# Four banks for turned scores, turned maxima among them, and other banks for last values and output products

## What was changed

Turned tiles go round four banks; the turned maxima take one place of that ring at two points (`MT_SLOTS`), so that a turned score there waits for the maxima's low part. The last tiles go round six banks in a new order. The first maxima's rows are issued by ScalarE's queue, the others still by SyncE's. The second half of the values is placed in another bank and read by VectorE before the low parts of queries and keys 2 and 3, and the first scores' banks and waits follow. Output products 1 to 3 of an element are lent `t_bank` and the first `s_bank`; the next element's first scores and turned probabilities wait until they are read. The rows of the second feed-forward product (`down`) get other banks.

```diff
+MT_SLOTS = (6, 6 + 4 * GH)
-PLACED = {..., "v1": (5, 6), ..., "down": (4, 3, 4, 1), "mt": (2,)}
-LENT = {("rope", 1): 3, ("rope", 2): 4, ("proj", 2): 4, ("proj", 3): 5, ("wo0", 2): 0, ("wo0", 3): 6}
+PLACED = {..., "v1": (5, 0), ..., "down": (4, 1, 2, 3), "mt": (2, 2, 3, 2)}
+LENT = {("rope", 1): 3, ("rope", 2): 4, ("wo1", 1): 3, ("wo1", 2): 4, ("wo1", 3): 5, ("proj", 2): 4, ("proj", 3): 5, ("wo0", 2): 0, ("wo0", 3): 6}
...
-        s_ring, t_ring = s_bank + m_bank[0:1], t_bank + m_bank[1:2]
-        first_ring = s_bank + m_bank[0:2] + t_bank
+        s_ring = s_bank + m_bank[0:1]
+        t_ring = t_bank[1:2] + m_bank[1:3] + t_bank[0:1]
+        last_ring = [s_bank[0], t_bank[0], s_bank[1], t_bank[1], m_bank[0], m_bank[1]]
+        first_ring = s_bank + [m_bank[1], m_bank[0]] + t_bank
...
+        def ring_slot(n):
+            return n + sum(n >= first for first in MT_SLOTS)
         def turned_bank(n):
             if n < WIDE_FROM:
-                return t_ring[n % 3]
-            return (t_ring + s_ring)[(n - WIDE_FROM) % 6]
+                return t_ring[ring_slot(n) % 4]
+            return last_ring[(n - WIDE_FROM) % 6]
...
+        def max_rows(eng, b, g, part):
+            eng.wait_ge((mrhi_ready, mrlo_ready)[part].sem, (mrhi_ready, mrlo_ready)[part].at(b, g + 1))
+            for par in range(2):
+                row = par * HALF + part
+                eng.dma_start(mrow[g % 2][row:row + 1, :, :]..., mr[par * 8:par * 8 + 8, part, :]...).then_inc(m_loaded[g % 2].sem, 16)
...
-                for g in range(NG):
-                    max_rows(b, g)
+                for g in range(1, NG):
+                    if g >= 2:
+                        sp.wait_ge(t_full.sem, t_full.at(b, L0T + 4 * GH * (g - 1)))
+                    for part in range(2):
+                        max_rows(sp, b, g, part)
...
                 max_high(0)
-                for t in range(TT):
+                max_rows(act, b, 0, 0)
+                half_tanh1(0)
+                max_rows(act, b, 0, 1)
+                for t in range(1, TT):
                     half_tanh1(t)
...
                 elif b:      # scores0 and turn_probs0, first two units
                     pe.wait_ge(p1_ready.sem, p1_ready.at(b, 0))
+                    pe.wait_ge(sg_step.sem, sg_step.at(b, 0))
...
                 def scores_first(m):
                     if m >= 6:
                         pe.wait_ge(mx1_done.sem, mx1_done.at(b, m - 5))
-                    elif m >= 3:
-                        pe.wait_ge(lo_ready.sem, lo_ready.at(b, (1, 3, 4)[m - 3]))
+                    elif m >= 4:
+                        pe.wait_ge(lo_ready.sem, lo_ready.at(b, m - 1))
+                    elif m == 3:
+                        pe.wait_ge(v1_ready.sem, v1_ready.at(b, 2))
                     elif m == 2:
-                        pe.wait_ge(xnT_ready.sem, xnT_ready.at(b, 2 * DC))
-                    else:
-                        pe.wait_ge(v1_ready.sem, v1_ready.at(b, m + 1))
+                        pe.wait_ge(lo_ready.sem, lo_ready.at(b, 1))
+                    elif m == 0:
+                        pe.wait_ge(v1_ready.sem, v1_ready.at(b, 1))
...
                 def turn_max(g):
                     misc_take(pe, b, ("mt", g))
+                    if g:
+                        pe.wait_ge(p1_ready.sem, p1_ready.at(b, (3, 19, 33)[g - 1]))
...
+                        slot = ring_slot(n) - 4      # scores_turned
                         if n >= WIDE_FROM + 6:
                             pe.wait_ge(p1_ready.sem, p1_ready.at(b, n - 5))
-                        elif n >= WIDE_FROM + 3:
-                            pe.wait_ge(mx1_done.sem, mx1_done.at(b, 4 * NH - 5 + n - WIDE_FROM))
-                        elif n >= 3:
-                            pe.wait_ge(p1_ready.sem, p1_ready.at(b, n - 2))
+                        elif n >= WIDE_FROM:
+                            k3, in_t = divmod(n - WIDE_FROM, 2)
+                            if in_t:
+                                pe.wait_ge(p1_ready.sem, p1_ready.at(b, WIDE_FROM - 2 + k3))
+                            else:
+                                pe.wait_ge(mx1_done.sem, mx1_done.at(b, 4 * NH - 2 + k3))
+                        elif slot < 0:
+                            pe.wait_ge(e_ready.sem, e_ready.at(b, n + 1))
+                        elif slot == MT_SLOTS[0]:
+                            pe.wait_ge(mrlo_ready.sem, mrlo_ready.at(b, 2))
+                        elif slot == MT_SLOTS[1] + 1:
+                            pe.wait_ge(mrlo_ready.sem, mrlo_ready.at(b, 3))
                         else:
-                            pe.wait_ge(e_ready.sem, e_ready.at(b, n + 2))
+                            earlier = slot - (slot > MT_SLOTS[0]) - (slot > MT_SLOTS[1] + 1)
+                            pe.wait_ge(p1_ready.sem, p1_ready.at(b, earlier + 1))
...
-                for j in range(4):
-                    low_part(j)
+                low_part(0)
+                low_part(1)
                 values1(1)
+                low_part(2)
+                low_part(3)
```

More of the change, by code:

```diff
@@ L87, in misc_order @@
     return order
-PLACED = {"xt": (2, 0), "xh": (3, 0), "qk": (1, 2, 3, 4), "v1": (5, 6), "dup": (2, 2, 2, 2, 3, 4, 2, 3), "down": (4, 3, 4, 1), "mt": (2,)}
-LENT = {("rope", 1): 3, ("rope", 2): 4, ("proj", 2): 4, ("proj", 3): 5, ("wo0", 2): 0, ("wo0", 3): 6}
+PLACED = {"xt": (2, 0), "xh": (3, 0), "qk": (1, 2, 3, 4), "v1": (5, 0), "dup": (2, 2, 2, 2, 3, 4, 2, 3), "down": (4, 1, 2, 3), "mt": (2, 2, 3, 2)}
+LENT = {("rope", 1): 3, ("rope", 2): 4, ("wo1", 1): 3, ("wo1", 2): 4, ("wo1", 3): 5, ("proj", 2): 4, ("proj", 3): 5, ("wo0", 2): 0, ("wo0", 3): 6}
 def misc_banks(order):
@@ L443, in deal @@
                         eng.dma_start(dst[rows, 2 * g:2 * g + 2, :].bitcast(F32), src).then_inc(dealt[g].sem, 16)
+        def max_rows(eng, b, g, part):
+            eng.wait_ge((mrhi_ready, mrlo_ready)[part].sem, (mrhi_ready, mrlo_ready)[part].at(b, g + 1))
+            for par in range(2):
+                row = par * HALF + part
+                eng.dma_start(mrow[g % 2][row:row + 1, :, :].bitcast(F32).rearrange("o h (t c) -> o (h t) c", c=P),
+                              mr[par * 8:par * 8 + 8, part, :].bitcast(F32)).then_inc(m_loaded[g % 2].sem, 16)
         @block.sync
@@ L476, in spill @@
                             sp.dma_start(rows[:, part, :], src[:, 1 - part, :]).then_inc(spilled[half].sem, 16)
[L478 to L488, removed]
             def store_values(b):
@@ L1142, in scores1 @@
                     hp, t, par = i // 8, i // 2 % 4, i % 2
-                    pe.wait_ge(mx1_done.sem, mx1_done.at(b, m - 2 if m >= FIRST + 3 else m - 3))
+                    pe.wait_ge(mx1_done.sem, mx1_done.at(b, m - 2 if m >= FIRST + 2 else m - 3))
                     rows = slice(par * HALF, (par + 1) * HALF)
@@ L1200, in down @@
                     misc_take(pe, b, name)
-                    if t == TT - 1:
+                    if t == 1:
                         pe.wait_ge(mx1_done.sem, mx1_done.at(b, FIRST))
```

## The computation

```python
xn = _layernorm(x)
s = _L0_attn_ref(xn, ...)            # 16 heads of 128, rotary, a window of 64 keys and 32 front keys
g = _silu(_L0_ffn_ref(xn, ...))      # ternary weights
x = x + s * g
xn = _layernorm(x)
# second attention: 16 heads of 16
Q, K, V = xn @ Wq + bq, xn @ Wk + bk, xn @ Wv + bv
scores = einsum('bhqd,bhkd->bhqk', q, k) / sqrt(16)
out = einsum('bhqk,bhkd->bhqd', softmax(scores), v)
s = out.transpose(0, 3, 2, 1).reshape(b, s, 256) @ Wo + bo
g = _silu(_L1_ffn_ref(xn, ...))      # 1024 wide, gelu
x = x + s * g
```

## Where the time went without the edit

| what | value |
|---|---|
| time, median of 3 runs | 891.53 us (890.85 to 893.26) |
| the profiled execution's own time | 894.08 us |
| its span | 892.3 us |
| TensorE matmuls busy | 802.5 us (90%) |
| VectorE busy | 625.3 us (70%) |
| ScalarE busy | 469.9 us (53%) |
| GpSimd busy | 305.6 us (34%) |
| mean granted TensorE clock | 0.954 |

### Profiler output for the unedited kernel

One profiled execution on the slowest core, in us unless ns is written; L12 is line 12 of the kernel. 1 busy time (PEld: TensorE's weight loads), 2 busy tenths in 40 slices (PEclk: granted clock), 3 DMA queues, 4 the chain that ended last, 5 costly groups with the idle time before them and its releaser, 6 DMA issues.

```text
span 892.3 us, 13263 instructions
## 1 busy us (share of the span) xinstructions
PE 802.5 (90%) x4608; PEld 489.2 (55%) x4608; DVE 625.3 (70%) x1655; ACT 469.9 (53%) x946; POOL 305.6 (34%) x260
## 2 busy tenths in 40 slices
PE   4787857999898999999898999999898999999896
PEld 2454536845334666765434766765434666765433
DVE  6969687675786567776886577776886577776772
ACT  3774545153576676233576576233576576233474
POOL 0847552030103788100202788100202788200201
PEclk9977887899899999999999999999999999999899
DMA  8231002049001211019101311019101310018200
GB/s 257 72 84 42 1 0 83 19 132 223 2 3 30 78 54 31 1 72 239 23 3 30 79 54 30 1 71 236 26 3 30 79 30 1 1 71 222 40 3 24
DMA packets 56818, 55.37 MB, mean 62 GB/s; under 512 B 14256, under 2 KB 43312, under 8 KB 56752
## 3 DMA queue, kind: packets, MB, share of 16 engines
q1 hardware_dynamic: 53024, 49.70, 20.0%
q10 hardware_dynamic: 3408, 3.78, 1.7%
q0 software_dynamic: 320, 1.05, 0.4%
HBM read 39.00 MB, written 15.24 MB: 61 GB/s over the span
## 4 chain that ended last, share of the span: by engine, by line
PE 61%; DVE 17%; issue 11%; ACT 6%; POOL 2%; DMA 2%; SPq 0%; POOLq 0%; ACTq 0%; DVEq 0%
PE bank L908 10%; PE bank L1017 6%; PE bank L1003 5%; PE bank L942 5%; PE bank L1192 5%; PE bank L1207 5%; PE bank L1119 4%; PE bank L1177 4%; PE bank L984 3%; PE bank L952 2%; PE bank L1145 2%; PE bank L1182 2%; POOL region L593 2%; DVE mx L1555 2%; ACT region L752 2%
## 5 line engine op out<-in xcount | busy, mean ns | idle before, releaser
L1555 DVE TENSOR_REDUCE mx<-bank 128x1 f32<-128x512 f32 x256 | 162.7, 683 | 40.0 <-PE bank L1145 33.4
L593 POOL TENSOR_TENSOR region<-region 128x512 f32<-128x512 f32 x80 | 105.7, 1322 | 177.1 <-DVE region L1377 172.4
L858 ACT ACTIVATE region<-bank 128x512 f32<-128x512 f32 x256 | 136.3, 597 | 54.1 <-PE bank L1182 50.1
L908 PE MATMUL bank<-xnT,wrope 128*128 128x512 f32 x320 | 149.9, 612 | 9.3 <-ACT region L735 7.7
L752 ACT ACTIVATE region<-region,nb 128x128 f32<-128x128 f32 x256 | 81.5, 390 | 91.0 <-DVE nb L1384 90.8
L908 PEld LDWEIGHTS bank<-xnT,wrope 128*128 128x128 f32 x320 | 59.4, 196 | 73.0 <-issue 68.4
L589 POOL TENSOR_TENSOR region<-region,sin_sb 128x512 f32<-128x512 f32 x60 | 82.0, 1367 | 44.6 <-ACT region L735 43.9
L1177 PE MATMUL bank<-Qp,Kp 64*128 64x512 f32 x256 | 77.3, 476 | 14.2 <-issue 7.3
L622 POOL TENSOR_TENSOR region<-region,bo_bc 128x256 f32<-128x256 f32 x16 | 11.7, 729 | 225.3 <-DVE region L1433 225.3
L733 ACT ACTIVATE region<-bank 64x512 f32<-64x512 f32 x80 | 47.5, 594 | 66.5 <-DVE region L1370 54.1
L1370 DVE TENSOR_TENSOR region<-bank,cos_sb 128x512 f32<-128x512 f32 x80 | 54.3, 686 | 37.3 <-PE bank L908 37.2
(11 more groups left out here) (142 smaller groups left out, 1388.9 us busy)
## 6 DMA issues: line engine op xcount, KB each, us to landing
wrope<-in_wrope SPq DMA_DIRECT2D x80, 128.0 KB, 2.2
scratch<-region SPq DMA_DIRECT2D x16, 512.0 KB, 5.2
Qp<-scratch SPq DMA_DIRECT2D x56, 128.0 KB, 3.6
Kp<-scratch SPq DMA_DIRECT2D x56, 128.0 KB, 3.8
scratch<-region SPq DMA_DIRECT2D x16, 256.0 KB, 5.8
X<-in_x SPq DMA_DIRECT2D x4, 512.0 KB, 4.1
out<-X SPq DMA_DIRECT2D x16, 128.0 KB, 2.1
VW<-v_rows SPq DMA_DIRECT2D x16, 102.0 KB, 2.9
```

What stands on the lines that cost most here:

```text
L593: nc.gpsimd.tensor_tensor(dst, dst, tiles(sw[:, r % 2, :], i), ALU.add)\
L858: nc.scalar.activation(P1[:, n % 8, :], turned_bank(n)[:, :], ACT.Exp, scale=SCALE1)\
L908: mm = nc.tensor.matmul(misc(b, name)[:, 0:width], lhs(c), xnT[:, c, :], start=(c == 0), stop=(c == DC - 1))
L1555: nc.vector.tensor_reduce(mx1[:, g % 2, column:column + 1], scores_bank(m)[:, :], AX.X, ALU.max)\
```

## Timing with the edit

Run time went down by 2.8%.

The changed kernel takes 867.06 us (median of four runs, 866.01 to 868.22), against 892.39 us for the kernel before in the same comparison (median of four, 890.85 to 894.29). The ratio is 0.9715, 95% interval 0.9689 to 0.9742: 25.3 us less. The profiled execution took 866.01 us, with a span of 864.2 us and a mean granted clock of 0.966; the one before had a span of 892.3 us and a clock of 0.954, so the two traces lie 28.1 us apart.

The account below looks back on a forecast made before the run. TensorE, 90% busy over the span, was taken to set the end. Gains of 12.5 + 9 + 1 = 22.5 us, with 2 us off for new collisions between banks, gave 871 us, range 861 to 881.

Parts of the forecast that it names:

- the hand-over between elements: Hand-over to the next element: output products in banks that come free earlier save about 4.2 us each, 12.5 us for three.
- the last element's output products: End of the last element: it has no rope products, so its output products gain nothing.
- The second attention: Second attention of the four elements: removing waits for maxima's rows and for exponentials gains 9 of 14.2 us.
- an unnamed wait of 7.3 us: Second attention: TensorE waits for first maxima's rows behind SyncE's other transfers, 7.3 us in four waits; ScalarE's queue removes that.
- a fourth bank for the turned scores: Second attention: one more bank removes 30 waits for an exponential, 6.9 us, with part given back to VectorE.
- premise that TensorE sets the end there: First attention stretch: TensorE, busy 27.25 of 30.10 us against 25.49 for VectorE and 19.92 for ScalarE, sets the end.
- the first scores: Start of an element's scores: they wait 3.9 us for the values; dealt rows come due soon behind, so 1 us gained.
- The 2 us set aside for new collisions: Whole kernel: 2 us taken off the summed gain for new collisions between banks.
- way to slower: Turned and next scores queue longer; 3 us a time, twice in four elements, products gaining nothing: about 900 us; slower 0.04.

## Review

### Why the prediction was right, and where its terms were off

871 us was forecast, with 861 to 881 as the range; 867.06 us was measured. Gains by stretch are read from the two traces, which lie 28.1 us apart.

**The main cause is the hand-over between elements: 14.1 us, half of the gain.** The prediction said that the output products wait for banks which ScalarE empties late, that TensorE then runs at a lower clock, and that other banks would save 4.2 us at each of three hand-overs (its two numbers, 2.5 us of waiting and half of 3.74, come to 4.4). Each fell from 13.39 to 8.67 us, so 4.7; the last element's output products gained nothing, as forecast. With only this part in the kernel before, all three took 8.67 us at clock 1.00 and the kernel took 880.66 us instead of 890.23, ratio 0.9892. Pause and clock can be told apart: three kernels with another part of the change alone, and so the old banks, had nine such hand-overs, seven of 11.7 us at clock 1.00 and two of about 13.3 us with a stretch at about 0.6. So ending the pause is worth 3.0 us, and the clock behind it 1.7 us where it falls. With the pause it fell at five of twelve hand-overs, without it at none of twelve. That it fell at all three in the trace before is 5.1 of the 14.1 us, and luck for the size forecast; in how many it falls in an execution without a trace is not known. The Trainium skill ("TensorE: Matmul & The Clock Gate", A second HAM failure mode: psum-queue depth-cycling) tells of a kernel whose clock goes up and down because short pauses come while it cycles through PSUM banks; the trace agrees, with 0.54 behind bank waits of 1.73 and 0.77 us.

**The second attention: 9 us counted, 10.2 measured; the total was right, its make-up less so.** The prediction read an unnamed wait of 7.3 us as the first maxima's rows, held up behind SyncE's transfers. That was right: with these rows alone on ScalarE's queue, the stretch to the first turned score fell to 16.2 us in every element, as it did in the changed kernel (8.0 us in all). The Trainium skill ("DMA: Bandwidth & Descriptors", Issuing engines are not separate DMA queues) says that issuing from several engines saves only sequencer time, usually small beside the transfer. Here that time included SyncE's other work: the first maxima's rows went out 6.9 us after their copy (416.05 to 422.97), and now 0.28 us after it.

The prediction also let a fourth bank for the turned scores remove 6.9 us of waits on exponentials, with part given back to VectorE. The waits went, but the two middle elements, at clock 1.00 before and after, gained nothing from the first turned score to the next element's first work (45.24 and 45.28 us before, 45.23 and 45.30 after). The 2.2 us that are measured lie in the first and last element, where the clock before was lower (0.93, against 1.00 and 0.97), so that the total came near 9 us is partly luck. Alone, the fourth bank took 0.7 us off such a stretch, and the earlier rows alone added 0.7. The prediction's premise that TensorE sets the end there, as it was busy for 27.25 of 30.10 us, does not hold in the changed kernel: with VectorE's maxima over half of the keys, the four stretches became 15.4 us shorter, and the time 848.74 us. So VectorE's maxima, and the banks that they empty, set the pace.

**The step that missed was the first scores**, the 16 score tiles that are computed before the dealt rows are there (queries and keys that transfers put in place). The prediction counted 1 us of the 3.9 us that they waited for the values, as dealt rows would come due soon behind. The traces show 2.95 us for the stretch of these scores, and no wait for dealt rows in the changed kernel. Beside the other parts, it is worth more still: the changed kernel without this part took 873.60 us, ratio 0.9805 against 0.9715, about 8 us by the ratios and 6.5 by the medians. Alone it was worth nothing that could be measured (0.9983, 0.9955 to 1.0011). In the second element SyncE then sent the first maxima's rows at nearly the same distance from the first scores, 27.6 us against 27.4, and TensorE waited there instead; over the four elements that wait grew from 7.3 to 8.6 us. The pause of 1.0 us in the first scores is also one behind which the clock can fall. With the pause, in elements 2 to 4 of five kernels, it fell in seven of fifteen cases; in three kernels without it, in none of nine. The first element is different: the clock fell there in seven of the eight kernels, in the changed kernel to 0.69 behind another pause, 1.4 us for ScalarE's gelu, which was not there before.

**The 2 us set aside for new collisions** were not needed as a term of their own: waits on VectorE's maxima grew by 2.0 us (1.6 to 3.6), waits on their negation by 1.1 us, and the 1.4 us in the first element are new, but all lie inside the stretches measured above. The prediction's way to slower was worked out too low: without the products' 12.5 us, 10 us of gain are left, and 24 us of cost would have made about 906 us, not 900. It did not come about: the kernel is 25.3 us faster, with the products' gain whole.

**The parts don't simply add up.** Measured alone, the four ratios sum to a gain of 2.2% (0.0108, 0.0055, 0.0042 and 0.0017), and the whole to 2.85%; with about 0.3% of uncertainty on each, this difference alone is not clear of noise. What shows it is the first scores' part, worth nothing alone and 0.9% in company, and the traces: a gain ahead of a queued transfer turns into a longer wait for it, and a pause left in place is at times followed by a lower clock, which eats what another part gained. What decides whether the clock falls behind a pause of one microsecond stays open: the kernel before had that pause in the first scores without a fall in elements 2 to 4, and two kernels with one part changed had falls there.

### What to carry to other kernels

Where a job waits for a bank, look for a bank whose reader ends earlier before looking for a faster reader; a pause between two bursts of TensorE costs itself and, at times, the clock behind it (3.0 and 1.7 us here). A small transfer that TensorE needs should not queue behind large ones on one engine's in-order stream; as long as it does, gains ahead of it are lost in the wait for it. When a wait is taken away, ask which engine is next in line: here one more bank ended 6.9 us of waits on ScalarE's exponentials, and VectorE's maxima, next in line, left nothing of that in the two elements with an equal clock.

### What was not expected of the hardware

The granted clock fell behind the same pause in some elements and kernels and not in others: of windows of some 6.5 us with a pause of 1.0 us near the start of the first scores, some have a mean clock of 0.74 to 0.77 and others of 1.00. And a wait can stand beside busy time: of two score matmuls that take 0.40 us as a pair, side by side, the second's weight load waited 0.52 us for VectorE's maximum, so that the pair took 0.97 us one after the other, with no idle time of TensorE. So a stretch with TensorE busy for 27.92 of 30.10 us was held by VectorE, and became shorter when VectorE had less to do.
